# A fused attention and two-FFN kernel: two FF weight loads and the b_ff2 additions move on GpSimd's queue, LN2 scaling is spread over more tiles

### What does this kernel compute?

```python
# x: (4, 4096, 1024) f32; first layer:
h = layer_norm(x, ln1_g, ln1_b)
q, k, v = h @ wq, h @ wk, h @ wv            # 4 heads of 256
q = softmax(q * scale, -1);  k = softmax(k * scale, -2)   # k over the tokens
context = einsum('bhnd,bhne->bhde', k, v)
attn = einsum('bhnd,bhde->bhne', q, context)
x1 = x + attn @ wo + bo
h = layer_norm(x1, ln2_g, ln2_b)
x2 = x1 + gelu(h @ w_ff1 + b_ff1) @ w_ff2 + b_ff2         # 1024 -> 4096 -> 1024
x = _layernorm(x + (x2 @ w_d + b_d))
# second layer: gated FFN on dequantized int8 weights, 1024 -> 3072 -> 1024
x = _layernorm(x + (silu(x @ wg.T) * (x @ wu.T)) @ wd.T)
```

### Which lines change?

ScalarE: the eight scalings of token block 0 are placed after tiles 9, 10, 11 and 12 (one each), 13 and 14 (two each), where two each followed tiles 11 to 14. GpSimd: the load of FF1's first weights into S[2], one transfer, is issued before the last six `bo` additions, as soon as `cw` is done and the x rows have landed, where it followed them and attention tile 6. The load of FF2's first weights into S[1], and the 16 `b_ff2` additions behind it, now also wait until row 14's transposing transfer has landed. One wait stands twice in the new code; the second is passed already.

```diff
@@ scalar_program
         for i in range(16):
             attn_ln(i)
-            if 11 <= i < 15:
-                scale_h2(0, 2 * i - 22)
-                scale_h2(0, 2 * i - 21)
+            for c in {9: (0,), 10: (1,), 11: (2,), 12: (3,), 13: (4, 5), 14: (6, 7)}.get(i, ()):
+                scale_h2(0, c)
@@ gpsimd_program
             add_bo(i)
         gp.wait_ge(*p_cw.at(7))
         gp.wait_ge(*d_row[15].at("xc"))
+        gp.wait_ge(*d_row[15].at("xc"))
+        load(2, f1_d, 0, "f1_0")
         for i in range(10, 16):
             add_bo(i)
-        gp.wait_ge(*p_o.at(6))
-        load(2, f1_d, 0, "f1_0")
         gp.wait_ge(*p_o.at(15))
+        gp.wait_ge(*d_row[14].at("h2"))
         load(1, f2_d, 0, "f2_0")
         for i in range(16):
             add_bff2(i)
```

### What did one profiled run look like?

The page is one execution under the profiler, slowest core; times in us unless marked ns, Lnnn a source line. Parts: engine busy times, 40 slices in busy tenths (PEclk is TensorE's granted clock), DMA queues, the critical chain, the costliest instruction groups (busy, mean ns, idle before and its releaser), DMA issues.

```text
span 1355.1 us, 18812 instructions; the slowest of 8 cores (1334.1 to 1355.1 us)
## 1 busy us (share of the span) xinstructions
PE 1304.2 (96%) x6204; PEld 595.1 (44%) x6204; DVE 941.0 (69%) x1208; ACT 452.3 (33%) x800; POOL 686.1 (51%) x503
## 2 busy tenths in 40 slices
PE   6999999999949999999999999999999999999996
PEld 5444444454413444444444444444444444444442
DVE  6757875356892237887777767754678888987777
ACT  5723332214643412222222235530221222343224
POOL 0034332227094014545545426537487888777853
PEclk9999999999979999999999999999999999999999
DMA  9683551477848002464755359955022222233203
GB/s 218 167 163 86 109 110 39 76 158 218 153 81 141 0 0 32 68 109 73 125 94 93 62 145 198 217 135 176 1 94 94 94 93 94 88 113 116 90 32 125
DMA packets 141615, 145.01 MB, mean 107 GB/s; under 512 B 93264, under 2 KB 126288, under 8 KB 137552
## 3 DMA queue, kind: packets, MB, share of 16 engines
q1 hardware_dynamic: 125152, 97.34, 27.2%
q0 software_dynamic: 16080, 46.14, 18.7%
q10 hardware_dynamic: 288, 0.33, 0.1%
HBM read 152.70 MB, written 8.39 MB: 119 GB/s over the span
## 4 chain that ended last, share of the span: by engine, by line
PE 90%; DVE 6%; DMA 2%; issue 1%; ACT 1%; DVEq 0%; SPq 0%; ACTq 0%; POOLq 0%
PE PS L702 28%; PE PS L738 12%; PE PS L730 9%; PE PS L532 6%; PE PS L561 5%; PE PS L674 4%; PE PS L630 4%; PE PS L692 4%; PE PS L659 4%; PE PS L546 4%; PE PS L645 3%; DVE T L1374 3%; PE PS L574 2%; PE PS L712 2%; DVE HT L1029 1%
## 5 line engine op out<-in xcount | busy, mean ns | idle before, releaser
L738 PE MATMUL PS<-F,GB 128*128 128x512 bf16 x768 | 181.3, 379 | 1.5 <-ACT GB L1571 1.1
L1160 DVE TENSOR_TENSOR R<-R,PS 128x1024 f32<-128x1024 f32 (+1 forms) x118 | 118.3, 1018 | 58.1 <-PE PS L738 57.8
L730 PE MATMUL PS<-WN,GB 128*128 128x512 bf16 x576 | 136.1, 379 | 0.0
L1838 POOL TENSOR_TENSOR FX<-F 128x512 bf16<-128x512 bf16 x24 | 27.6, 1152 | 213.8 <-PE PS L702 128.9
L1793 POOL TENSOR_TENSOR acc<-acc,Ering 128x1024 f32<-128x1024 f32 x31 | 66.2, 2136 | 109.4 <-ACT Ering L1498 107.2
L738 PEld LDWEIGHTS PS<-F,GB 128*128 128x128 bf16 x768 | 71.6, 97 | 98.3 <-issue 23.1
L532 PE MATMUL PS<-S,HT 128*128 128x512 bf16 x448 | 101.6, 379 | 0.7 <-DVE HT L1029 0.5
L1616 ACT ACTIVATE qc<-PS 128x1024 f32<-128x1024 f32 x40 | 41.0, 1024 | 169.7 <-PE PS L702 169.7
L1137 DVE SCALAR_TENSOR_TENSOR R<-PS,R 128x1024 f32<-128x1024 f32 x74 | 90.4, 1221 | 4.3 <-PE PS L730 0.6
L730 PEld LDWEIGHTS PS<-WN,GB 128*128 128x128 bf16 x576 | 54.6, 98 | 70.0 <-issue 10.4
L645 PE MATMUL PS<-T,S 128*128 128x512 bf16 x256 | 59.4, 393 | 22.0 <-DVE T L1374 19.1
(11 more groups left out here) (201 smaller groups left out, 2700.1 us busy)
## 6 DMA issues: line engine op xcount, KB each, us to landing
F<-wff POOLq DMA_DIRECT2D x24, 1024.0 KB, 12.0
WG<-wgT SPq DMA_DIRECT2D x10, 1024.0 KB, 8.0
WU<-wuT SPq DMA_DIRECT2D x10, 1024.0 KB, 10.3
WN<-wdT SPq DMA_DIRECT2D x10, 1024.0 KB, 5.3
xsA<-xkv SPq DMA_DIRECT2D x16, 512.0 KB, 5.7
xsB<-xkv SPq DMA_DIRECT2D x16, 512.0 KB, 4.0
R<-xkv SPq DMA_DIRECT2D x16, 512.0 KB, 7.7
xsD<-xkv SPq DMA_DIRECT2D x16, 512.0 KB, 4.3
```

The source lines that it names most:

```text
L730: mm = e.matmul(bank(hf), gtile(k, hc, t), WN[k % 2][:, hc * 1024 + hf * 512:hc * 1024 + hf * 512 + 512], start=(hc == 0), stop=(hc == 3))
L738: mm = e.matmul(bank(b), gtile(k, hc, t), F2[k % 2][:, hc * 1024 + hf * 512:hc * 1024 + hf * 512 + 512], start=(hc == 0), stop=(hc == 3))
L1160: e.tensor_tensor(rrow(i)[:, cols], rrow(i)[:, cols], bank(b, 2)[:, cols], ALU.add).then_inc(*v_r(f))
```

### How fast was the old version?

| | us |
| --- | --- |
| Median of 3 runs | 1365.44 |
| The runs | 1365.44, 1520.69, 1359.53 |
| The profiled execution, its own time | 1356.66 |
| Its span on core 1, the slowest (granted clock 0.990) | 1355.1 |
| Spans of the other seven cores (granted clock 0.995 to 0.998) | 1334.1 to 1338.7 |

### Faster or slower?

Run time went down by 1.6%.

The changed kernel takes 1338.2 us (median of 5 runs, 1337.88 to 1338.93) against 1359.53 for the kernel before (median of 5 runs now; the four undisturbed ones 1357.38 to 1365.44); the ratio is 0.9843, 95% interval [0.9817, 0.9868].

A forecast was written before the change was run, and what follows sets the result against it. TensorE was taken to bound the kernel, with one core losing time: its 1355.1 us span falls to 1338.7, less half a microsecond, plus 1.6 us to 1340, then 1342 for unprofiled runs; range 1335 to 1356.

The forecast's parts named there:

- the interleaving of two engines on single cores: Around FF1's second token block: how GpSimd's additions and VectorE's scalings interleave decides whether a core loses about 19 us.
- The size of the loss, about 19 us: On core 1, FF1's second token block waits 18.81 us for VectorE's four scalings; core 1's span is 1355.1, the next 1338.7.
- VectorE would be through before GpSimd starts: At token block 1's scalings: four at 0.4 us end near 376.6, before row 14's transposing transfer lands near 377.5.
- the early FF1 load removes no wait: Load of FF1's first weights, issued during attention: the weights come earlier, which removes no wait.
- the spread scaling about half a microsecond: ScalarE's scalings of token block 0: the last ends about half a microsecond sooner, out of a 2.59 us wait.
- A rival reading: End of attention: FF2's load beside the last transposing transfers is what counts; holding only additions gives 1357 to 1362 us.
- two terms: Whole kernel: span falling to the next core's 1338.7 less half a microsecond; some 3 us for unprofiled runs, making 1342.
- The way it could have ended slower: Attention, tile 9: early FF1 transfer stalls ScalarE while one core's scalings still meet the additions; about 1368 us.

### Why was the prediction right: VectorE shut out by a stream of GpSimd additions?

The main cause of the gain is one wait. In the kernel before, sixteen back-to-back `b_ff2` additions on GpSimd (36.83 us on core 1) began just ahead of four short scalings on VectorE that FF1's second token block needs, and on some cores one scaling did not run until all the additions were done: 34.48 us for an instruction that takes 0.41 us undisturbed. TensorE then stood for 18.81 us on that core; such a core is called stalled here. With the additions held until row 14's transposing transfer has landed, all four scalings take 1.38 us together and the wait is gone. With that wait alone the time fell to 0.9851 of before, [0.983, 0.9871]; with it taken out of the changed kernel the ratio was 1.0001, [0.999, 1.0012].

- **That the interleaving of two engines on single cores sets the time of all eight: right, and it strikes more often than the one profile showed.** There one core of eight stalled. In 12 undisturbed executions of the kernel before, 44 of 96 core spans lay at 1351.0 to 1358.6 us, 52 at 1331.5 to 1338.1 and none between, and every execution had at least two of the long ones. Nor is it even chance: 38 of the 44 fell on the odd-numbered cores, all 12 executions having one on core 7, which did not stall in the profiled one. In none of the 40 core spans of the changed kernel did it occur.
- **The size of the loss, about 19 us: right for the wait; TensorE's clock comes on top.** The means of the stalled and the other spans differ by 1356.1 - 1334.7 = 21.4 us. The wait itself is 18.8 us on the stalled core of the kernel before and 20.9 on three cores that stalled with the wait taken out of the change. After it TensorE was granted 0.50 (1.2 GHz) at first, and 6 us of work held 15 matmuls where the next 6 us at full clock held 30. The prediction took the whole from two spans, and so had the clock in it without naming it. The clock also fell on cores that did not stall, after the wait for ScalarE that remains: on the slowest core of the changed kernel it was 0.57 in the 4 us from 378, with 12 matmuls, and 1.00 in the next 4, with 20.
- **That VectorE would be through before GpSimd starts: right.** The scalings ended 1.75 us before the first addition on the slowest core, and 1.75 to 1.80 on the others. FF2's weights then landed 15.5 us after their issue at 379.94, near 395.4, and were first read at 405.65; the additions ended near 417, and nothing on TensorE waited for them.
- **That the early FF1 load removes no wait and the spread scaling about half a microsecond: right.** TensorE's wait for ScalarE went from 2.59 to 2.05 us. In the time neither part shows: both without the hold gave no gain, and the hold without them gave as much as the whole change (mean core spans of 1334.7 and 1334.5 us). A rival reading, that FF2's transfer slowed the last transposing transfers, fell: with the additions alone held and the transfer left in place, the ratio was 0.9854, [0.9833, 0.9876], from two of four executions; in the other two one core was late, in the one that was profiled because its transfers were slow from before the change acts.
- **The forecast of 1342 us against 1338.2: two terms were too large.** The sum gave 1340, from the span of the second slowest core of before, 1338.7 us, less half a microsecond; the slowest core of the changed kernel took 1336.3. Then up to 3 us were put on top because unprofiled runs of the kernel before lay that much above the profiled one. The runs point to the stall as the source of those 3 us, though none tests it alone: the profiled execution had one stalled core, while twelve others had two to five, and they took 1356.3 and 1359.74 us with two, 1359.97 and 1360.14 with five. Without stalls the profiled 1337.88 us and the median of 1338.2 agree within 0.4 us.
- **The way it could have ended slower, ScalarE held up by the early FF1 transfer, did not occur.** With the FF1 load ahead of the first rows' transposing transfers, one of those landed only after 14.3 us on core 1, but ScalarE's waits up to the end of attention were for VectorE's statistics as before, 17.2 us in all on the slowest core against 17.8 on the stalled core of before, and none for a transfer.

What stays open is what decides whether a core stalls, and why it is mostly the odd-numbered ones in the kernel before. With the wait taken out of the change, scalings that became ready about 2.45 us after the first addition were shut out to the end on three cores and let in after one addition on a fourth, in one and the same execution. That it takes a stream without gaps is shown: with each addition waiting for the end of the one ahead, 0.18 us more for each, the scalings met the additions at the same offset, took 2.57 us each, and no core of 32 stalled (ratio 0.9859, [0.9843, 0.9875]).

### What carries over to other kernels?

When a short VectorE instruction shows a duration of a whole GpSimd stream, order the stream behind it or give the stream gaps; either was worth the full 1.4 to 1.6% here. A wait on the last of the short instructions was as good as the one on a transfer, and it is the safer one: no semaphore binds the transfer to the scalings, and it was its time of landing that let the additions start 1.75 to 1.80 us behind them. Read every core of a profile: a loss that strikes a core in some executions and not in others sets the time of every one once eight cores take part. Sort the core spans of several executions; two separate clusters point to such a loss, the distance between them is its price, and a trace has to show the cause.

### What did the runs show of the hardware?

- A bf16 scaling in place (128x512) on VectorE takes 0.41 us; while GpSimd adds (128x1024, f32, both inputs in SBUF) it takes about 2.43 us, the length of one addition (2.35 us), or as much as 34.5 us, the rest of the stream. The additions are the cause: held back, 0.41 us on all eight cores.
- The Trainium skill, "SBUF — State Buffer", section "Who interferes with whom", says that VectorE's two-port modes and GpSimd share a port pair, and that whichever issues first holds it for the whole instruction while the other "fully blocks". The scalings of about 2.43 us agree with that; no run here shows that it is the port. The 34.5 us do not follow from a wait for one instruction: there VectorE did not get its turn between some fifteen additions, and with each of them waiting for the end of the one ahead, 0.18 us more for each, it did.
- The f32 additions of VectorE that read PSUM (128x1024, 1.22 us) ran at that length beside GpSimd's additions (at 409.45 on core 6 of the changed kernel) and after them (at 419.81).
- On a core that stalled with the wait taken out of the change, TensorE stood idle from 386.98 to 407.90 us; its granted clock was 0.57 on average from 388 to 400, 0.50 (1.2 GHz) from 400 to 411, the first 3 us of work included, 0.57 from 411 to 414 and 1.00 (2.4 GHz) from 414 to 420. The wait of about 2 us for ScalarE did not always lower it: from 376 to 380 the same core held 20 matmuls at 1.00, where the slowest core of the changed kernel had 12 at 0.57 in the 4 us after its like wait.
